# Top-32 attention on one core: the weights that are not picked are subtracted on GpSimd, and the attention loop is written out

## Chip, cores and metric

The kernel runs on 1 core of one Trainium2 chip. The metric is the device time of one execution in microseconds (us); the median of three timed runs is given. The engines are TensorE (PE), VectorE (DVE), ScalarE (ACT), GpSimd (POOL) and the DMA queues, of which SyncE (SP) issues most. Each engine works through its own list of instructions in order and waits on semaphores.

## What is computed

The reference is a gated cross-attention block followed by a mixture of experts. Only the first half of it is touched:

```python
Q = (x_text @ Wq).reshape(Bb, Tt, H, DH)
K = (x_vision @ Wk).reshape(Bb, Gg, H, DH)
scores = jnp.einsum('bthd,bghd->bhtg', Q, K) / np.sqrt(DH)
topv, topi = jax.lax.top_k(scores, K_TOP)          # K_TOP = 32 of 77
probs = jax.nn.softmax(topv, axis=-1)
attn = jnp.zeros_like(scores).at[bi, hi, ti, topi].set(probs)
attn_mean = attn.mean(axis=1)
c_t = jnp.einsum('btg,bgd->btd', attn_mean, x_vision @ Wv)
scale_in, shift_in = jnp.split(c_t @ W_film_in + b_film_in, 2, axis=-1)
x = x * (1.0 + mod_gate * scale_in) + mod_gate * shift_in
```

There are 32 batches of 128 tokens, 4 heads and 77 context rows. After this come a long convolution over the tokens, an MLP, and the experts.

## The kernel before

The attention half is a software pipeline of N = 8 steps. A step is a group of 4 batches (GROUP = 4); tokens lie on the 128 partitions. For group i the stages are, by function:

- `stats_a` (DVE, mean and variance), `rstd_a` (GpSimd, eight small operations for 1/sqrt), `norm_a` (ACT, 4 instructions into `xl`, after the fourth of the eight), `affine_a` (GpSimd: one copy of 512 columns, four multiplications of 128, two operations of 512).
- `tr_a` (PE transposes), `trev_a` (ACT), `qkv_a` (PE), `qkvev_a` and `vev_a` (ACT evictions of Q, K and of V into `V_next`), `v_a` (GpSimd moves `V_next` to `V`; `vev_a` of group i+1 waits for `v_a` of group i, and `v_a` of group i for `cT_a` of group i-1).
- `scores_a` (PE) and `s_a` (ACT, scores into `S`), one head at a time.
- `topk_a` (DVE), per head: 4 rounds. A round is 4 MAX8 (the 8 largest of 77 per token, one instruction for each batch) and 4 match_replace, which overwrite these 8 in `left` by PICKED (-3e38). After four rounds 32 values are overwritten. `left` has two buffers, used by even and odd heads. After the first round `neg_max` is made, and `exp_a` (ACT, 4 instructions of 77 columns) writes exp(S - max) of all 77 into `P`.
- `select_a` (DVE), 4 instructions per head, one head behind `topk_a`: P = (left == PICKED) * P, and their row sums go to `total`.
- `share_a` (DVE, reciprocal and one product), `weights_a` (GpSimd, A = P * share for all heads), `attnT_a` (PE: 16 products with the identity, which transpose and add up the heads), `attnTev_a` (ACT), `cT_a` (PE), `cTev_a` (ACT), `film_a` (PE, 4 pairs of matmuls, one pair for each batch; it waits for `cTev_a` of its group and for `vev_a` two groups on), `fo_a` (ACT, two evictions a batch, into `FI` and `FO`), `xin_a` (GpSimd, two operations on XIN, waits for all of FI).

The order on each engine is written by hand in `dve_a`, `pool_a`, `act_a` and `pe_a`, which are the bodies of a step. `steps_of` emits steps 0 and 1 and the last one plainly, and runs steps 2 to 6 in a hardware loop (`Fori`); `apart` and `apart_pool` put a tiny instruction into the looped body. Group i's second half (`attnT_a` and on) runs in step i+1, beside the first half of group i+2: in step i the functions get i-1, i and i+1. Between steps 0 and 1 ACT runs `kernel_out` and GpSimd `kernel_parts` (the convolution's kernel).

Of the kernel before, what the change touches and what calls it, by code (L numbers as in the profile page):

```python
# [37 lines left out]
ROUNDS = 4  # L38
# [45 lines left out]
def build(nc, t, out):  # L84
    with ExitStack() as ctx:
# [53 lines left out]
        idle = sb("idle", [1, 1])  # L139
        idle_pool = sb("idle_pool", [128, 4])  # L140
# [24 lines left out]
        top = sb("top", [128, ROUNDS, GROUP, 8])  # L165
# [37 lines left out]
        for name in """loads_first loads_kernel loads_skip kg_mag loads_mlp loads_moe x_loaded ctx_loaded bn_done consts kg_chain kg_pool kg_act  # L203
            kg_mm kern_out kern_skip kern_split kpad_written toep_loaded masks masks_clear v_moved rev rev_act rev_dve
            film_params gates_done rows_scaled xb stats_a rstd_a norm_a pool_a tr_a trev_a bias_ready qkv
            qkvev scores S_ready max_done repl_done_even repl_done_odd neg_done exp_done sel_done share_done weights attnT
# [4 lines left out]
        repl_done_of = (st.repl_done_even, st.repl_done_odd)  # L211
# [5 lines left out]
        def apart(eng, i):  # L217


            if not isinstance(i, int):  # L220
                nc.vector.memset(idle[:, :], 0.0)

        def apart_pool(i, k=0):

            if not isinstance(i, int):
                nc.gpsimd.tensor_tensor(idle_pool[:, k:k + 1], mhalf[:, 0:1], mhalf[:, 0:1], ALU.add)


        PER = dict(stats=GROUP, rstd=8, norm=GROUP, pool=7, tr=1, trev=1, bias=1, qkv=3, qkvev=3, scores=H,
                   S=H, neg=H, exp=H * GROUP, share=2, weights=1, attnT=1, attnTev=1, cT=1, cTev=1, film=GROUP, fo=GROUP, xin=2, fi=GROUP)  # L230
# [139 lines left out]
        def s_a(eng, i, h):  # L370
            wait(eng, st.scores, i, H, h + 1)
            wait(eng, st.sel_done, i, PER["exp"], (h + 1) * GROUP - PER["exp"])
            wait(eng, st.exp_done, i, PER["exp"], (h + 1) * GROUP - PER["exp"])
            nc.scalar.activation(S[:, h, :, :].rearrange("p j g -> p (j g)"), PS[:, 4 + h, 0:GG], ACT.Copy,
                                 scale=SCALE).then_inc(st.S_ready, 1)


        def topk_a(eng, i, h):
            wait(eng, st.S_ready, i, H, h + 1)
            apart(eng, i)  # L380

            l, repl_done = left[h % 2], repl_done_of[h % 2]
            for r in range(ROUNDS):
                for j in range(GROUP):
                    if r:
                        eng.wait_ge(repl_done, (r - 1) * GROUP + j + 1)
                    src = l[:, j, :] if r else S[:, h, j, :]
                    nc.vector.max(top[:, r, j, :], src).then_inc(st.max_done, 1)  # L388
                for j in range(GROUP):
                    eng.wait_ge(st.max_done, r * GROUP + j + 1)  # L390
                    src = l[:, j, :] if r else S[:, h, j, :]
                    nc.vector.match_replace(l[:, j, :], top[:, r, j, :], src, PICKED).then_inc(repl_done, 1)  # L392
                if r == 0:
                    wait(eng, st.exp_done, i, PER["exp"], (h + 1) * GROUP - PER["exp"])
                    nc.vector.tensor_scalar(neg_max[:, h, :], top[:, 0, :, 0], -1.0, None,  # L395
                                            ALU.mult).then_inc(st.neg_done, 1)
                    if h:
                        select_a(eng, i, h - 1)
            eng.sem_clear(st.max_done)


        def select_a(eng, i, h):
            wait(eng, st.exp_done, i, PER["exp"], (h + 1) * GROUP)
            eng.wait_ge(repl_done_of[h % 2], ROUNDS * GROUP)
            apart(eng, i)
# [4 lines left out]
            eng.sem_clear(repl_done_of[h % 2])  # L410
# [9 lines left out]

        def share_a(eng, i):
            wait(eng, st.sel_done, i, PER["exp"], H * GROUP)
            wait(eng, st.weights, i, 1, 0)
            nc.vector.reciprocal(share[:, :, :], total[:, :, :]).then_inc(st.share_done, 1)
            wait(eng, st.share_done, i, 2, 1)
# [5 lines left out]
        def weights_a(eng, i):  # L431
            wait(eng, st.share_done, i, 2, 2)
# [38 lines left out]
        def film_a(eng, i):  # L471
            wait(eng, st.cTev, i, 1, 1)
            last = min(i + 2, N - 1) if isinstance(i, int) else i + 2
# [15 lines left out]
        def xin_a(eng, i):  # L489
            wait(eng, st.pool_a, i, PER["pool"], 3 + GROUP)  # L490
            wait(eng, st.fi, i, GROUP, GROUP)
            apart_pool(i)
# [3 lines left out]
            apart_pool(i)  # L496
# [3 lines left out]
        def xb_a(eng, i):  # L500
            wait(eng, st.stats_a, i, PER["stats"], GROUP)
            wait(eng, st.norm_a, i, GROUP, GROUP)
            apart_pool(i, 3)
# [68 lines left out]
        def steps_of(eng, body, between=(), first=2, last=1):  # L572


            for i in range(first):
                body(eng, i, i > 0, True)
                if i < len(between):
                    between[i]()
            with eng.Fori(first, N - last) as i:
                body(eng, i, True, True)  # L580
            for i in range(N - last, N):
                body(eng, i, True, i < N - 1)
# [933 lines left out]
        def _(pool):  # L1516
# [88 lines left out]
            steps_of(pool, pool_a, (kernel_parts,))  # L1605

# [9 lines left out]
        def _(act):  # L1616
# [45 lines left out]
            steps_of(act, act_a, (kernel_out,))  # L1662

# [30 lines left out]
        def _(dve):  # L1694
# [87 lines left out]
            steps_of(dve, dve_a)  # L1782
            dve.wait_ge(st2.prep_pe, 1)
# [145 lines left out]
```

## Time and profile before

| what | us |
|---|---|
| median of 3 runs | 688.43 (687.58 to 690.77) |
| profiled execution, its own time | 689.71 |
| its span, first to last instruction | 687.9 |
| DVE busy | 488.6 (71%) |
| PE busy | 462.8 (67%) |
| POOL busy | 346.2 (50%) |
| ACT busy | 278.7 (41%) |
| attention pipeline (8 steps) | about 47.7 to 280 |

The mean granted TensorE clock is 0.792 of full speed. The shares are means over a kernel with very different stages: the attention pipeline takes about a third of the span, and what the change touches is read from that third.

### The profile page before, as it was taken

What the parts mean: (1) busy time and instruction counts of PE and PEld (TensorE: products, weight loads), DVE (VectorE), ACT (ScalarE), POOL (GpSimd) and SP (SyncE); (2) the same over time, 40 slices, a digit from 0 to 9 for tenths busy, and PEclk for the clock granted to TensorE, in tenths of its full rate; (3) what the DMA queues carried; (4) which work ended last, traced back from release to release, by engine and by line L of the source; (5) the groups of instructions that cost most, each with busy time, mean ns of one, the idle gap of its engine ahead of it and who ended that gap; (6) DMA issues with size and microseconds to landing.
All of it is one profiled execution on the core that took longest, in us unless ns stands there. A gap on an engine that the chain in (4) does not pass through costs nothing.

```text
span 687.9 us, 14472 instructions
## 1 busy us (share of the span) xinstructions
PE 462.8 (67%) x3710; PEld 336.9 (49%) x3710; DVE 488.6 (71%) x2923; ACT 278.7 (41%) x658; POOL 346.2 (50%) x438
## 2 busy tenths in 40 slices
PE   0526275577956877778576766959795767879940
PEld 0424245264553633558354442838484655757730
DVE  7948999999999999512478684756575747535538
ACT  5705264351644533321466552627261534334410
POOL 6997358374473730353322564564555656624420
PEclk9857597875878659775689876989897978989985
DMA  4000053725610000001600002020202122222137
GB/s 132 22 2 14 1 98 67 145 53 91 115 29 7 0 1 0 0 5 32 241 1 0 21 32 55 22 75 24 70 29 67 41 67 71 83 71 56 47 124 264
DMA packets 58742, 39.13 MB, mean 57 GB/s; under 512 B 40185, under 2 KB 52537, under 8 KB 58425
## 3 DMA queue, kind: packets, MB, share of 16 engines
q1 hardware_dynamic: 52912, 28.27, 16.9%
q0 software_dynamic: 4320, 8.92, 3.9%
q10 hardware_dynamic: 1448, 1.19, 0.7%
q8 instruction: 31, 0.51, 0.3%
q14 instruction: 31, 0.25, 0.1%
HBM read 26.22 MB, written 12.14 MB: 56 GB/s over the span
## 4 chain that ended last, share of the span: by engine, by line
DVE 33%; PE 28%; issue 12%; POOL 12%; DMA 8%; ACT 4%; SPq 2%; DVEq 0%; POOLq 0%; ACTq 0%
DVE top L388 8%; DVE Y L392 6%; DVE left_odd L392 5%; PE PS L745 5%; PE PS L767 3%; PE PS L1116 3%; POOL TOEP L1544 3%; DVE X L1153 2%; DMA XS<-XIN 2%; POOL YP L1144 2%; DVE Y L408 2%; PE PS L1099 2%; PE PS L1104 2%; DMA TOEP<-XS 2%; PE PS L1106 2%
## 5 line engine op out<-in xcount | busy, mean ns | idle before, releaser
L1144 POOL DMA_INDIRECT YP<-TOEP x71 | 69.2, 974 | 92.0 <-DVE TOEP L1091 57.5
L1130 DVE SCALAR_TENSOR_TENSOR TOEP<-PS,TOEP 128x512 f16<-128x512 f32 x71 | 49.1, 691 | 80.5 <-ACT TOEP L1126 80.5
L445 PE MATMUL PS<-ident,Y 128*77 128x128 f32 x256 | 45.7, 361 | 51.3 <-POOL Y L434 51.3
L914 POOL DMA_INDIRECT XS<-XIN x64 | 62.7, 979 | 24.8 <-issue 17.7
L445 PEld LDWEIGHTS PS<-ident,Y 128*77 128x77 f32 x256 | 44.2, 212 | 53.4 <-issue 48.4
L1126 ACT ACTIVATE TOEP<-PS 128x512 f16<-128x512 f32 x71 | 42.3, 596 | 54.5 <-PE PS L1106 53.4
L1106 PE MATMUL PS<-TOEP 128*128 128x128 f16 x284 | 61.8, 235 | 0.0
L1104 PE MATMUL PS<-TOEP 128*128 128x128 f16 x284 | 61.4, 235 | 0.0
L1105 PE MATMUL PS<-TOEP 128*128 128x128 f16 x284 | 60.6, 231 | 0.0
L1116 PE MATMUL PS<-TOEP 128*128 x284 | 56.2, 278 | 5.7 <-DVE TOEP L1138 4.6
L392 DVE MATCH_REPLACE8 Y<-top,Y 128x77 f32<-128x77 f32 x256 | 53.9, 220 | 0.0
L695 POOL TENSOR_TENSOR rs<-mv,mhalf 128x4 f32<-128x4 f32 x24 | 26.4, 1099 | 53.3 <-DVE mv L687 36.8
L388 DVE MAX8 top<-Y 128x8 f32<-128x77 f32 x320 | 52.0, 222 | 0.0
L1117 PE MATMUL PS<-TOEP 128*128 x284 | 51.8, 222 | 0.0
L1085 ACT ACTIVATE TOEP<-PS 128x256 f16<-128x256 f16 x71 | 27.0, 381 | 58.9 <-PE PS L1077 58.9
L745 PE MATMUL PS<-xlT,W1g 128*128 128x512 f32 x64 | 46.3, 873 | 6.5 <-ACT TOEP L752 4.4
L417 ACT ACTIVATE Y<-Y,neg_max 128x77 f32<-128x77 f32 x128 | 35.2, 348 | 32.0 <-DVE neg_max L395 32.0
L477 PE MATMUL PS<-WF,CT 128*128 128x512 f32 x64 | 45.6, 802 | 0.0
L286 ACT ACTIVATE xl<-X,rs 128x128 f32 (+1 forms) x32 | 13.2, 481 | 78.1 <-POOL rs L272 46.0
L1077 PE MATMUL PS<-ident,TOEP 128*128 128x128 f16 x142 | 21.7, 240 | 30.1 <-DMA TOEP<-XS 28.4
L752 ACT ACTIVATE TOEP<-PS,b1p 128x512 f32<-128x512 f32 x32 | 21.8, 687 | 48.8 <-PE PS L745 48.5
L392 DVE MATCH_REPLACE8 left_odd<-top,left_odd 128x77 f32<-128x77 f32 x192 | 40.5, 220 | 0.0
(279 smaller groups left out, 1393.3 us busy)
## 6 DMA issues: line engine op xcount, KB each, us to landing
TOEP<-kpad SPq DMA_DIRECT2D x8, 1024.0 KB, 9.3
TOEP<-XS SPq DMA_DIRECT2D x71, 65.0 KB, 1.9
TOEP<-in_E SPq DMA_DIRECT2D x2, 2048.0 KB, 11.2
FO<-YP SPq DMA_DIRECT2D x8, 512.0 KB, 6.6
X<-in_x SPq DMA_DIRECT2D x8, 256.0 KB, 6.5
out<-X SPq DMA_DIRECT2D x8, 256.0 KB, 3.4
YP<-TOEP POOLq DMA_INDIRECT x71, 2.3
XS<-XIN POOLq DMA_INDIRECT x64, 2.4
```

Source lines behind the costliest of these rows:

```text
L388: nc.vector.max(top[:, r, j, :], src).then_inc(st.max_done, 1)
L392: nc.vector.match_replace(l[:, j, :], top[:, r, j, :], src, PICKED).then_inc(repl_done, 1)
L445: last = nc.tensor.matmul(PS[0:G, 3, j * T:(j + 1) * T], A[:, h, j, :], ident[:, :], start=h == 0, stop=h == H - 1)
L745: nc.tensor.matmul(PS[:, 1 + c % 2, :], W1g[:, c * 128:(c + 1) * 128], hT[:, :], start=True, stop=True).then_inc(st2.up, 1)
L914: nc.gpsimd.indirect_dma_start(out=XS.ap(), out_offset=bass.IndirectOffsetOnAxis(ap=slots[:, s, n:n + 1], axis=0), in_=xrow[:, s, n % GROU ...
L1104: nc.tensor.matmul(o, w[0], x[0], start=False, stop=False, skip_group_check=True)
L1105: nc.tensor.matmul(o, w[0], x[1], start=False, stop=False, skip_group_check=True)
L1106: last = nc.tensor.matmul(o, w[1], x[0], start=False, stop=c == CH - 1, skip_group_check=True)
L1116: nc.tensor.matmul(o, h[0], E2s[:, bass.ds(e, 1), c, :], start=c == 0, stop=False, skip_group_check=True)
L1117: nc.tensor.matmul(o[:, D:], h[1], E2s[:, bass.ds(e, 1), c, 0:D], start=False, stop=c == CH - 1, skip_group_check=True)
L1130: nc.vector.scalar_tensor_tensor(out=hids_flat[:, j % HS_RING, 1, :], in0=PS[:, 4 + j % 2, :], scalar=0.0, in1=hids_flat[:, j % HS_RING, 0 ...
L1144: nc.gpsimd.indirect_dma_start(out=YP.ap(), out_offset=bass.IndirectOffsetOnAxis(ap=dest[:, j:j + 1], axis=0), in_=ys[:, j % YS_RING, :], ...
```

## The change

- `select_a` is gone. In its place `dropped_a` on ACT takes exp(left - max) of what is left after four rounds (the picked ones, at -3e38, give zero), and `drop_a` on GpSimd subtracts it from `P`, in one operation of 308 columns a head. What stays in `P` are the exponentials of the picked scores.
- The sum is taken over the 32 picked values: `dropped_a` also takes the exponentials of `top` (4 instructions of 32 columns a head) into `chosen`, and `share_a` begins with one tensor_reduce over `chosen` (512 columns to 16).
- `top` has two buffers now, by parity of the head. `topk_a` of head h waits, ahead of its first MAX8, for the top exponentials of head h-2, and ahead of its first match_replace for `drop_a` of head h-2 (heads are counted through the steps).
- The order changes on three engines. DVE starts a step with head 0 and has `stats_a` and `bias_a` of the next group after it; `share_a` of the last group comes inside head 0, after its first round. GpSimd's and ACT's lists are re-ordered as the diff shows.
- All eight steps are written out; the hardware loop, `apart` and `apart_pool` are gone.

```diff
         def topk_a(eng, i, h):
             wait(eng, st.S_ready, i, H, h + 1)
-            apart(eng, i)
-            l, repl_done = left[h % 2], repl_done_of[h % 2]
+            wait(eng, st.top_exp, i, PER["exp"], (h - 1) * GROUP)
+            l, best = left[h % 2], top[:, h % 2]
             for r in range(ROUNDS):
...
+                if r == 0:
+                    wait(eng, st.dropped, i, H, h - 1)
                 for j in range(GROUP):
                     eng.wait_ge(st.max_done, r * GROUP + j + 1)
...
                 if r == 0:
-                    wait(eng, st.exp_done, i, PER["exp"], (h + 1) * GROUP - PER["exp"])
-                    nc.vector.tensor_scalar(neg_max[:, h, :], top[:, 0, :, 0], -1.0, None,
+                    nc.vector.tensor_scalar(neg_max[:, h, :], best[:, 0, :, 0], -1.0, None,
                                             ALU.mult).then_inc(st.neg_done, 1)
-                    if h:
-                        select_a(eng, i, h - 1)
+                    if h == 0 and i > 0:
+                        share_a(eng, i - 1)
-        def select_a(eng, i, h):
-            wait(eng, st.exp_done, i, PER["exp"], (h + 1) * GROUP)
-            eng.wait_ge(repl_done_of[h % 2], ROUNDS * GROUP)
-            apart(eng, i)
-            for j in range(GROUP):
-                p = P[:, h, j, :]
-                nc.vector.scalar_tensor_tensor(out=p, in0=left[h % 2][:, j, :], scalar=PICKED, in1=p, op0=ALU.is_equal,
-                                               op1=ALU.mult, accum_out=total[:, h, j:j + 1]).then_inc(st.sel_done, 1)
+        def dropped_a(eng, i, h):
+            wait(eng, st.neg_done, i, H, h + 1)
+            wait(eng, st.picked, i, PER["exp"], (h + 1) * GROUP)
+            l = left[h % 2]
+            for j in range(GROUP):
+                nc.scalar.activation(l[:, j, :], l[:, j, :], ACT.Exp,
+                                     bias=neg_max[:, h, j:j + 1]).then_inc(st.left_exp, 1)
+            wait(eng, st.share_done, i, PER["share"], 1 - PER["share"])
+            for j in range(GROUP):
+                nc.scalar.activation(chosen[:, h, j, :].rearrange("p (r n) -> p r n", r=ROUNDS), top[:, h % 2, :, j, :],
+                                     ACT.Exp, bias=neg_max[:, h, j:j + 1]).then_inc(st.top_exp, 1)
+        def drop_a(eng, i, h):
+            wait(eng, st.left_exp, i, PER["exp"], (h + 1) * GROUP)
+            wait(eng, st.exp_done, i, PER["exp"], (h + 1) * GROUP)
+            nc.gpsimd.tensor_tensor(P[:, h, :, :], P[:, h, :, :], left[h % 2][:, :, :],
+                                    ALU.subtract).then_inc(st.dropped, 1)
         def share_a(eng, i):
-            wait(eng, st.sel_done, i, PER["exp"], H * GROUP)
+            wait(eng, st.top_exp, i, PER["exp"], H * GROUP)
+            nc.vector.tensor_reduce(total[:, :, :].rearrange("p h j -> p (h j)"),
+                                    chosen.rearrange("p h j n -> p (h j) n"), AX.X,
+                                    ALU.add).then_inc(st.share_done, 1)
...
         def dve_a(eng, i, has_prev, has_next):
+            topk_a(eng, i, 0)
             if has_next:
                 stats_a(eng, i + 1)
                 bias_a(eng, i + 1)
-            topk_a(eng, i, 0)
             topk_a(eng, i, 1)
             topk_a(eng, i, 2)
             topk_a(eng, i, 3)
-            select_a(eng, i, H - 1)
-            share_a(eng, i)
 
         def pool_a(eng, i, has_prev, has_next):
+            if has_prev:
+                drop_a(eng, i - 1, H - 1)
+                weights_a(eng, i - 1)
             if has_next:
                 rstd_a(eng, i + 1)
                 affine_a(eng, i + 1)
+            drop_a(eng, i, 0)
             v_a(eng, i)
+            drop_a(eng, i, 1)
             if has_prev:
                 xin_a(eng, i - 1)
-            weights_a(eng, i)
+            drop_a(eng, i, 2)
             xb_a(eng, i)
 
         def act_a(eng, i, has_prev, has_next):
+            if has_prev:
+                dropped_a(eng, i - 1, H - 1)
+            s_a(eng, i, 3)
+            exp_a(eng, i, 0)
+            if has_prev:
+                attnTev_a(eng, i - 1)
+            dropped_a(eng, i, 0)
             if has_next:
                 norm_a(eng, i + 1)
-            exp_a(eng, i, 0)
-            s_a(eng, i, 3)
-            if has_prev:
-                attnTev_a(eng, i - 1)
-            if has_next:
                 trev_a(eng, i + 1)
-            exp_a(eng, i, 1)
             if has_prev:
                 cTev_a(eng, i - 1)
+            exp_a(eng, i, 1)
             if has_next:
                 qkvev_a(eng, i + 1)
                 vev_a(eng, i + 1)
+            dropped_a(eng, i, 1)
+            if has_next:
                 s_a(eng, i + 1, 0)
+            if has_prev:
+                fo_a(eng, i - 1, (0, 1))
             exp_a(eng, i, 2)
             if has_next:
                 s_a(eng, i + 1, 1)
             if has_prev:
-                fo_a(eng, i - 1, (0, 1))
+                fo_a(eng, i - 1, (2, 3))
+            dropped_a(eng, i, 2)
             exp_a(eng, i, 3)
-            if has_prev:
-                fo_a(eng, i - 1, (2, 3))
             if has_next:
                 s_a(eng, i + 1, 2)
-        def steps_of(eng, body, between=(), first=2, last=1):
+        def steps_of(eng, body, between=()):
+            for i in range(N):
+                body(eng, i, i > 0, i < N - 1)
...
             steps_of(pool, pool_a, (kernel_parts,))
+            drop_a(pool, N - 1, H - 1)
+            weights_a(pool, N - 1)
...
             steps_of(act, act_a, (kernel_out,))
+            dropped_a(act, N - 1, H - 1)
...
             steps_of(dve, dve_a)
+            share_a(dve, N - 1)
```

## Rows read from the trace of the kernel before

**Rows 1.** The page's slices of the span: DVE busy and granted TensorE clock, in tenths.

```profile
DVE  7948999999999999512478684756575747535538
...
PEclk9857597875878659775689876989897978989985
```

**Rows 2.** One step: PE, PEld, DVE, ACT, POOL busy; then PEclk, DMA share, GB/s.

```profile
222.90:251.40 28.50, 23.78 (x104) 14.81 (x104) 27.66 (x247) 12.83 (x38) 15.46 (x23) 0.67 0.00 0
```

**Rows 3.** All instructions of `share_a`'s reciprocal: min/median/max ns, first and last start.

```profile
L424 DVE RECIPROCAL share<-total x8: 252/253/254, 78.3 to 279.4; 128x16 f32<-128x16 f32 x8
```

**Rows 4.** DVE in order of time, one step: start us, duration us, line, operation.

```profile
225.79 0.65 DVE L388 MAX8 top<-Y 128x8 f32<-128x77 f32 x4
226.37 0.07 DVE L392 MATCH_VALUE_LOAD Y<-top,Y 128x8 f32 x1
...
227.19 0.15 DVE L395 TENSOR_SCALAR neg_max<-top 128x4 f32<-128x4 f32 x1
227.26 0.65 DVE L388 MAX8 top<-Y 128x8 f32<-128x77 f32 x4
...
239.31 0.23 DVE L408 SCALAR_TENSOR_TENSOR Y<-left_odd,Y 128x77 f32<-128x77 f32 x1
...
239.95 0.65 DVE L388 MAX8 top<-Y 128x8 f32<-128x77 f32 x4
```

**Rows 5.** ACT in order of time, the same step.

```profile
229.24 1.65 ACT L286 ACTIVATE xl<-X,rs 128x128 f32 x4 [9.61 <-POOL rs L272]
230.79 1.09 ACT L417 ACTIVATE Y<-Y,neg_max 128x77 f32<-128x77 f32 x4
...
232.51 0.59 ACT L452 ACTIVATE AT<-PS 77x512 f32<-77x512 f32 x1 [0.31 <-PE PS L445]
233.00 0.58 ACT L323 ACTIVATE xlT<-PS 128x512 f32<-128x512 f32 x1
```

**Rows 6.** ACT, the one instruction of 32 columns: min/median/max ns.

```profile
L1660 ACT ACTIVATE dskip_up<-dskip x1: 229/229/229, 76.5 to 76.5; 128x32 f32<-128x32 f32 x1
```

**Rows 7.** Groups by line and shape, whole kernel: busy us, mean ns; idle before, releaser.

```profile
L1138 DVE TENSOR_REDUCE TOEP<-PS 128x128 f32<-128x256 f32 x71 | 29.6, 416 | 2.5 <-PE PS L1119 2.4
...
L434 POOL TENSOR_TENSOR Y<-Y,share 128x1232 f32<-128x1232 f32 x8 | 18.0, 2247 | 23.5 <-DVE share L426 23.5
...
L298 POOL TENSOR_TENSOR tmp<-tmp,row_params 128x512 f32<-128x512 f32 x8 | 10.1, 1267 | 0.7
...
L1019 DVE TENSOR_REDUCE XIN<-XIN 128x8 f32<-128x64 f32 x7 | 1.5, 220 | 0.2
```

**Rows 8.** The page's costliest groups: PE's products of `attnT_a`.

```profile
L445 PE MATMUL PS<-ident,Y 128*77 128x128 f32 x256 | 45.7, 361 | 51.3 <-POOL Y L434 51.3
```

**Rows 9.** GpSimd in order of time: `rstd_a` of step 0, then a later step.

```profile
53.93 0.20 POOL L265 TENSOR_TENSOR rs<-mv,eps 128x4 f32<-128x4 f32 x1
...
227.09 0.20 POOL L265 TENSOR_TENSOR rs<-mv,eps 128x4 f32<-128x4 f32 x1
...
231.13 0.61 POOL L293 COPY XL<-xl 128x512 f32 x1 [0.37 <-ACT xl L286]
...
236.96 1.25 POOL L353 TENSOR_TENSOR V<-V_next,ones 77x512 f32<-77x512 f32 x1
```

**Rows 10.** All engines in order of time at 253 us.

```profile
253.26 2.25 POOL L434 TENSOR_TENSOR Y<-Y,share 128x1232 f32<-128x1232 f32 x1 [0.78 <-DVE share L426]
...
254.60 0.93 DVE L395 TENSOR_SCALAR neg_max<-top 128x4 f32<-128x4 f32 x1
```

**Rows 11.** DVE in order of time: `stats_a` of group 1, in step 0.

```profile
47.66 0.87 DVE L235 BATCH_NORM_STATS2 stats<-X 128x6 f32<-128x128 f32 x4
48.45 0.36 DVE L238 BATCH_NORM_AGGREGATE mv<-stats 128x2 f32<-128x6 f32 x4
```

**Rows 12.** Busy time (columns as in rows 2), first and sixth stretch of `film_a`.

```profile
96.10:101.60 5.50, 5.45 (x12) 1.56 (x12) 5.50 (x50) 2.84 (x10) 0.00 (x0) 1.00 1.04 232
...
238.90:249.00 10.10, 10.05 (x13) 2.43 (x14) 10.10 (x96) 4.69 (x16) 0.00 (x0) 0.51 0.00 0
```

More of the change, by code:

```diff
@@ L37 @@
 GG = GROUP * G
-ROUNDS = 4
+K_TOP = 32
+ROUNDS = K_TOP // 8
 EPS = 1e-5
@@ L138, in build @@
         eps = sb("eps", [128, GROUP])
-        idle = sb("idle", [1, 1])
-        idle_pool = sb("idle_pool", [128, 4])
         taken = 0
@@ L164, in build @@
                 sb("left_odd", [128, GROUP, G])]
-        top = sb("top", [128, ROUNDS, GROUP, 8])
+        heads = FO[:, B - GROUP:B, :].rearrange("p j d -> p (j d)")
+        chosen = heads[:, 0:H * GROUP * K_TOP].rearrange("p (h j n) -> p h j n", h=H, j=GROUP)
+        top = heads[:, H * GROUP * K_TOP:H * GROUP * K_TOP + 2 * GROUP * K_TOP].rearrange(
+            "p (s r j n) -> p s r j n", s=2, r=ROUNDS, j=GROUP)
         neg_max = sb("neg_max", [128, H, GROUP])
@@ L210, in build @@
         st = type("Sems", (), S_)
-        repl_done_of = (st.repl_done_even, st.repl_done_odd)
         def sl(i):
             return bass.ds(i * GROUP, GROUP)
[L217 to L226, printed above, removed]
         PER = dict(stats=GROUP, rstd=8, norm=GROUP, pool=7, tr=1, trev=1, bias=1, qkv=3, qkvev=3, scores=H,
-                   S=H, neg=H, exp=H * GROUP, share=2, weights=1, attnT=1, attnTev=1, cT=1, cTev=1, film=GROUP, fo=GROUP, xin=2, fi=GROUP)
+                   S=H, neg=H, exp=H * GROUP, share=3, weights=1, attnT=1, attnTev=1, cT=1, cTev=1, film=GROUP, fo=GROUP, xin=2, fi=GROUP)
         def mean_var(eng, src, mvt, signal):
@@ L371, in s_a @@
             wait(eng, st.scores, i, H, h + 1)
-            wait(eng, st.sel_done, i, PER["exp"], (h + 1) * GROUP - PER["exp"])
+            wait(eng, st.picked, i, PER["exp"], (h + 1) * GROUP - PER["exp"])
             wait(eng, st.exp_done, i, PER["exp"], (h + 1) * GROUP - PER["exp"])
@@ L391, in topk_a @@
                     src = l[:, j, :] if r else S[:, h, j, :]
-                    nc.vector.match_replace(l[:, j, :], top[:, r, j, :], src, PICKED).then_inc(repl_done, 1)
+                    nc.vector.match_replace(l[:, j, :], best[:, r, j, :], src, PICKED).then_inc(
+                        st.repl_done if r < ROUNDS - 1 else st.picked, 1)
                 if r == 0:
-                    wait(eng, st.exp_done, i, PER["exp"], (h + 1) * GROUP - PER["exp"])
-                    nc.vector.tensor_scalar(neg_max[:, h, :], top[:, 0, :, 0], -1.0, None,
+                    nc.vector.tensor_scalar(neg_max[:, h, :], best[:, 0, :, 0], -1.0, None,
                                             ALU.mult).then_inc(st.neg_done, 1)
-                    if h:
-                        select_a(eng, i, h - 1)
+                    if h == 0 and i > 0:
+                        share_a(eng, i - 1)
             eng.sem_clear(st.max_done)
-        def select_a(eng, i, h):
-            wait(eng, st.exp_done, i, PER["exp"], (h + 1) * GROUP)
-            eng.wait_ge(repl_done_of[h % 2], ROUNDS * GROUP)
-            apart(eng, i)
-            for j in range(GROUP):
-                p = P[:, h, j, :]
-                nc.vector.scalar_tensor_tensor(out=p, in0=left[h % 2][:, j, :], scalar=PICKED, in1=p, op0=ALU.is_equal,
-                                               op1=ALU.mult, accum_out=total[:, h, j:j + 1]).then_inc(st.sel_done, 1)
-            eng.sem_clear(repl_done_of[h % 2])
+            eng.sem_clear(st.repl_done)
         def exp_a(eng, i, h):
@@ L431, in weights_a @@
         def weights_a(eng, i):
-            wait(eng, st.share_done, i, 2, 2)
+            wait(eng, st.share_done, i, PER["share"], PER["share"])
+            wait(eng, st.dropped, i, H, H)
             wait(eng, st.attnT, i, 1, 0)
@@ L472, in film_a @@
             wait(eng, st.cTev, i, 1, 1)
-            last = min(i + 2, N - 1) if isinstance(i, int) else i + 2
+            last = min(i + 2, N - 1)
             wait(eng, st.qkvev, last, 3, 3)
@@ L491, in xin_a @@
             wait(eng, st.fi, i, GROUP, GROUP)
-            apart_pool(i)
             z = XIN[:, sl(i), :]
@@ L570, in pe_a @@
                 scores_a(eng, i + 1, 3)
-        def steps_of(eng, body, between=(), first=2, last=1):
-            for i in range(first):
-                body(eng, i, i > 0, True)
+        def steps_of(eng, body, between=()):
+            for i in range(N):
+                body(eng, i, i > 0, i < N - 1)
                 if i < len(between):
                     between[i]()
[L579 to L582, printed above, removed]
         def rev_bank(g):
```

11 lines of the change are left out of this document (5 added, 6 removed).

## The prediction

> **What bounds the kernel now.** I read the page's slices first. DVE stands at 9 tenths from about the fourth slice to the sixteenth [rows 1]; that is the attention pipeline. The busy times by step come next: in a step of 28.5 us DVE works 27.7, PE 23.8, GpSimd 15.5 and ACT 12.8 [rows 2]. So DVE sets the pace, and the other three have room. The reciprocals of `share_a`, one a step, run from 78.3 to 279.4 us: seven intervals of 28.7 us [rows 3]. DVE's instructions in order of time give the prices. Four MAX8 take 0.58 us and four match_replace 0.82, so a round is 1.39 us, and the negated maximum costs 0.07 [rows 4]. A head of `topk_a` is 4 x 1.39 + 0.07 = 5.63 us, and `select_a` adds 0.64 [rows 4].
>
> **What the change takes off DVE.** Four `select_a` are 2.6 us a step. The sum over `chosen` comes in: tensor_reduce of 64 columns takes 0.22 and of 256 takes 0.42 [rows 7], hence 0.68 for 512. If DVE still set the pace, a step would be four heads (22.5), statistics and bias (1.4) and the share block with its wait (2.0), 25.9 us in place of 28.7. The waits of a step decide whether it does.
>
> **What it adds, on ACT and GpSimd.** An exponential of 77 columns comes every 0.25 us, four in 1.09 [rows 5]. The four of 32 columns are not in the trace. The one ACT instruction of that width takes 0.23 [rows 6], and four of 77 columns 1.09, which is the ceiling; if they overlap as the larger ones do, the floor is 0.5. I take 0.85, since the larger ones' step from start to start is mostly fixed cost. So `dropped_a` is 1.95 us a head, and ACT goes from 12.8 to about 20.6 us a step, which isn't a bound in itself. GpSimd's subtraction has 308 columns. Operations of 512 and 1232 take 1.27 and 2.25 [rows 7]; their line gives 0.99, and a line from the 0.20 of 4 columns [rows 9] to 1.27 gives 0.84. I take 0.93; GpSimd goes to about 19 us.
>
> **The chain that I expect to set the step.** `topk_a` of head 2 may not overwrite `left` before `drop_a` of head 0, and that stands in GpSimd's list behind `affine_a` of the next group. `affine_a` needs `norm_a`, which on ACT stands behind `dropped_a` of head 0, which stands behind `attnTev_a` of the last group, which needs PE's `attnT_a`, which needs `weights_a`, which needs `share_a`, now inside head 0. Before, `norm_a` stood first in ACT's list and `weights_a` needed nothing of ACT. Let T be the moment when head 3 of the last group is done on DVE. In us after T:
>
> - ACT is free at 0.3 (below), `dropped_a` of head 3 ends at 0.3 + 1.09 + 0.9 = 2.3. DVE has done its first round at 1.5 and waits 0.8.
> - Reduce 0.68 + reciprocal 0.30 + product 0.2: shares ready at 3.5. `weights_a` 2.25 [rows 7]: 5.8.
> - `attnT_a`: 45.7 us in 8 groups [rows 8], 5.7 each: 11.6 with the hand-over. `attnTev_a` holds ACT for 0.49 [rows 5]: 12.2.
> - `dropped_a` of head 0 (picked since 7.7): 14.2.
> - `norm_a` starts then, its factors having been ready since about 10.8: statistics done at 8.7, and from GpSimd's first small operation to ACT's start it is 229.24 - 227.09 = 2.15 [rows 5, 9]. From `norm_a`'s start to `affine_a`'s end it is 236.96 - 229.24 = 7.7 [rows 5, 9]: 21.9.
> - `drop_a` of head 0: 22.9. DVE has done head 1 at 14.7 and the first four MAX8 of head 2 at 15.3. It stands idle for 7.6 us.
> - Head 2 then needs 0.82 + 0.07 + 4.17 = 5.06 more, plus 0.35 for the maximum (below): 28.3. Head 3: 33.9.
>
> Head 3's own wait, for `drop_a` of head 1, is covered: V is moved at 24.1, `vev_a` ends at 24.8, ACT then does `dropped_a` of head 1, whose first half is ready at 25.8, and the subtraction ends at 26.8, ahead of 28.9. But PE's `film_a` starts only at 24.8 too, as it waits for `vev_a`. At the full clock it takes 5.5 us [rows 12] and ends at 30.3. Behind it on ACT stand the last `fo_a` (0.55), `dropped_a` of head 2 (1.95), `exp_a` of head 3 (1.0) and `s_a` (0.3): 34.1, which is the 0.3 above. Behind `xin_a` on GpSimd (2.6 us from 30.4) stands `drop_a` of head 2, done at 34.0, in time for the next step's first match_replace at T + 0.6. The second chain is thus level with the first; whatever film_a takes beyond 5.5 us lengthens the step one for one.
>
> The step is 33.9 us against 28.7. What the loop cost (no instruction there for some 0.6 us a step, and the small ones) is in the 28.7 and goes; it is inside the stall, so it earns nothing.
>
> **The maximum.** GpSimd starts `v_a` as head 2's match_replace start, and the negated maximum comes 0.9 us into its 1.25. In the trace this instruction takes 0.15 us as a rule and 0.93 where it was issued under `weights_a`: both end at 255.5 [rows 4, 10]. So I add 0.35 a step. The Trainium skill ("SBUF — State Buffer", "Who interferes with whom") has it that a tensor_scalar in a 2-port mode and a GpSimd instruction exclude each other for the whole instruction. By that rule, the trace agrees, work handed to GpSimd comes back as waits on DVE. If the maxima of heads 2 and 3 each waited for half of a 512-column operation (0.63), a step would be 0.9 us longer than I have it, 5.5 in all; with no such wait the sum would be 2 us shorter.
>
> **Ends.** Step 0: head 0 starts at 47.7 [rows 11] and ends at 53.7 with a short wait. Statistics 1.07: 54.7. GpSimd is free by then, having begun `rstd_a` at 53.93 with the statistics long there [rows 9]. `norm_a` at 56.9, `affine_a` done at 64.6, drop at 65.5, heads 2 and 3: T = 76.6. `kernel_out` and `kernel_parts` stand ahead of head 3's exponentials and subtraction, but end about 2.5 us later, within the same waits. Six steps of 33.9 bring T of step 7 to 280.0. Step 7 has no `affine_a`: head 2 waits for the top exponentials at 14.2, heads 2 and 3 end at 25.5, `dropped_a` at 27.4, the reciprocal starts at 28.2. It is the last: 308.2 against 279.4 [rows 3], 28.8 us later. What follows (reversal, convolution, MLP, experts) has its order unchanged and hangs on this point, so it shifts whole.
>
> **Film at the low clock.** The first six stretches of `film_a` before took 5.5, 5.5, 9.4, 7.2, 7.2 and 10.1 us; at a granted clock of 1.00 it is 5.5, at 0.51 it is 10.1 [rows 12], the levels of 2.4 and 1.2 GHz. The excess is 11.9 us. In a step five us longer with the same work, PE is idle more, so I can't say that the pattern stays; I take half, 6 us.
>
> **Sum.** The profiled execution took 689.7. 689.7 + 28.8 + 6 = 724.5; the median of the runs is 1.3 lower than it, hence 723.
>
> **Rivals.**
> - *DVE still sets the pace* (faster). It decides at one place: head 0's subtraction must be done 15.3 us after T, and I have it at 22.9. For it speak DVE's 9 tenths [rows 1] and the room on ACT and GpSimd; against it, that six terms on four engines would have to be 7.6 us shorter in all. Steps 1 to 6 at 25.9, step 0 at 24 and the last at 27 to its reciprocal put that at 254, 25 us earlier: 663. An outcome within 0.5% (3.4 us), about what a measurement of this kernel can tell from no change, would need a step of about 28.7, a chain 5 us shorter.
> - *Film at the low clock throughout*: 10.1 - 5.5 = 4.6 in six steps, 27.6 us instead of 6, 745; with before's pattern kept, 729. For it: three of six were under way to it; against: PE's load per us falls.
> - *All new terms at their floors, full clock*: 0.35 less for the small exponentials, twice in the chain, 0.09 for the subtraction, 0.35 for the maximum, 1.1 a step, 7 in all: 689.7 + 28.8 - 7 - 1.3 = 710. At their ceilings (1.09 twice, 0.99) it is 3 us more than 723, and with 5.5 us of waits for GpSimd 732.
>
> **Chances.** The chain as summed, half of film's excess: 0.55. Film mostly slow: 0.22. Floors and full clock: 0.12. DVE's pace: 0.08. Something between, near no change: 0.03. The likeliest gives 723; the range 706 to 742 leaves out the DVE case and the extreme of film. Faster 0.08, same 0.02, slower 0.90.
>
> **What would show it.** In the profile after: DVE idle some 7 us a step before a match_replace (L392's successor), released by GpSimd's subtraction; that subtraction directly behind `affine_a`'s last operation; ACT idle before `attnTev_a`, released by PE; reciprocals some 34 us apart; the rest of the kernel of the old length. If the subtraction ends before head 2's MAX8, the prediction is wrong in sign; if the stall is there and shorter, a term is too large; if steps differ by 4 us, film's clock did it.

## The result and the profile after

The changed kernel takes 738.25 us (median of 4 runs, 736.84 to 739.63), the kernel before 688.0 in the same series: a ratio of 1.072, 95% interval 1.068 to 1.076. It is slower by 50 us. The forecast was 723, in a range of 706 to 742. The profiled execution has a span of 735.4 us.

The page's slices, DVE busy and granted TensorE clock in tenths, answer to [rows 1]:

```profile
DVE  7867967685757676782164968484748556634438
...
PEclk9856567766767666688559988698989779889985
```

In the attention pipeline DVE is no longer at 9 tenths but mostly at 5 to 8, and the mean granted clock is lower: 0.68 from 45 to 330 us, where it was 0.75 from 45 to 280. The reciprocals of `share_a`, one a step (min/median/max ns, first and last start), answer to [rows 3]:

```profile
L426 DVE RECIPROCAL share<-total x8: 252/253/253, 79.6 to 328.6; 128x16 f32<-128x16 f32 x8
```

The seven intervals are 35.6 us long in the mean, where they were 28.7. The last one comes 49.2 us later than before; from it to the end it is 406.8 us, and was 408.5. So the whole loss lies in the attention pipeline. What DVE waited for from 45 to 345 us (us in total, times, longest). The rows name `top` and `chosen` as FO, because the changed kernel keeps both in the space of FO's last group; Y stands for `S`, `P` and the even `left`:

```profile
DVE Y L381 <- POOL Y L415: 50.9, 13, 7.3
DVE FO L375 <- ACT FO L409: 19.4, 9, 3.8
...
DVE total L421 <- ACT FO L409: 5.0, 7, 2.1
```

Two kinds of waits make it up. L381 is match_replace, held by the subtraction on GpSimd (L415), some 7 us once a step. L375 is MAX8, held by the exponentials of the picked values on ACT (L409). One step on DVE, in order of time (start, duration; in brackets the idle time before it and its releaser):

```profile
223.78 0.66 DVE L375 MAX8 FO<-Y 128x8 f32<-128x77 f32 x4 [3.70 <-ACT FO L409]
225.15 0.09 DVE L381 MATCH_VALUE_LOAD Y<-FO,Y 128x8 f32 x1 [0.71 <-POOL Y L415]
...
226.86 0.69 DVE L421 TENSOR_REDUCE total<-FO 128x16 f32<-128x512 f32 x1 [0.49 <-ACT FO L409]
227.58 0.25 DVE L426 RECIPROCAL share<-total 128x16 f32<-128x16 f32 x1
...
246.66 0.09 DVE L381 MATCH_VALUE_LOAD Y<-FO,Y 128x8 f32 x1 [6.95 <-POOL Y L415]
...
247.50 0.37 DVE L384 TENSOR_SCALAR neg_max<-FO 128x4 f32<-128x4 f32 x1
```

The same step on ACT, beside [rows 5], and on GpSimd, beside [rows 9]:

```profile
221.47 0.38 ACT L488 ACTIVATE FO<-PS 128x256 f32<-128x256 f32 x1
221.73 1.10 ACT L405 ACTIVATE Y<-Y,neg_max 128x77 f32<-128x77 f32 x4
222.73 0.94 ACT L409 ACTIVATE FO<-FO,neg_max 128x32 f32<-128x32 f32 x4
...
236.17 0.59 ACT L455 ACTIVATE AT<-PS 77x512 f32<-77x512 f32 x1 [4.60 <-PE PS L448]
236.66 1.10 ACT L405 ACTIVATE Y<-Y,neg_max 128x77 f32<-128x77 f32 x4
237.66 0.94 ACT L409 ACTIVATE FO<-FO,neg_max 128x32 f32<-128x32 f32 x4
238.50 1.63 ACT L274 ACTIVATE xl<-X,rs 128x128 f32<-128x128 f32 x4
```

```profile
228.12 2.25 POOL L437 TENSOR_TENSOR Y<-Y,share 128x1232 f32<-128x1232 f32 x1 [0.99 <-DVE share L428]
...
244.57 1.26 POOL L289 TENSOR_TENSOR XIN<-tmp,row_params 128x512 f32<-128x512 f32 x1
245.79 0.83 POOL L415 TENSOR_TENSOR Y<-Y 128x308 f32<-128x308 f32 x1
246.59 1.25 POOL L341 TENSOR_TENSOR V<-V_next,ones 77x512 f32<-77x512 f32 x1
```

Read as one line of events it is the forecast chain: weights at 228.1, PE's products until 236.1, `attnTev_a`, `dropped_a` of head 0, then only `norm_a`, the end of `affine_a`, the subtraction, and at 246.66 DVE goes on. The other half of the ring is in the first three ACT rows: `dropped_a` of head 2 (221.73) stands behind the last eviction of film (221.47), although head 2 was done on DVE at 214.4, and the next step's first MAX8 waits for it (3.70).

What the forecast had too small is `film_a`. Its six stretches of steps 1 to 6 take 8.7, 7.2, 10.2, 10.1, 10.1 and 10.1 us, beside 5.5, 5.5, 9.4, 7.2, 7.2 and 10.1 before. Three of them (columns as in [rows 2], to be read beside [rows 12]):

```profile
101.30:110.00 8.70, 8.69 (x13) 2.21 (x14) 8.70 (x76) 5.29 (x20) 0.84 (x1) 0.61 1.29 224
138.50:145.70 7.20, 7.20 (x13) 1.92 (x14) 7.20 (x64) 5.18 (x21) 0.84 (x1) 0.76 1.27 222
...
248.70:258.80 10.10, 10.10 (x14) 2.49 (x15) 8.97 (x78) 5.29 (x21) 0.83 (x1) 0.52 0.01 2
```

At a granted clock of 0.52 (the level of 1.2 GHz) it is 10.1 us. The excess over 5.5 in all is 23 us, not 6. The intervals between reciprocals follow it: 36.9, 35.6, 37.9, 37.6, 37.6 and 37.6 us, which is film plus 28.2 and 28.4 in the first two and plus 27.5 to 27.7 in the others. The seventh, of the last step, is 25.9 us.

### The profile page after: what moved, and what is told of

The parts are those of the page before. It is cut to its first block, busy times and chain, and to the rows that moved or that the text cites. A ratio compares the mean times of both kernels' runs of the same rounds, so it can differ in the third digit from the quotient of the medians.

```text
span 735.4 us, 14151 instructions
## 1 busy us (share of the span) xinstructions
PE 482.6 (66%) x3710; PEld 343.0 (47%) x3710; DVE 470.4 (64%) x2630; ACT 339.8 (46%) x914; POOL 373.2 (51%) x455
## 4 chain that ended last, share of the span: by engine, by line
PE 27%; DVE 14%; issue 7%; POOL 6%; DMA 5%; ACT 5%; SPq 1%; POOLq 0%; DVEq 0%; ACTq 0%
PE PS L747 4%; PE PS L1118 3%; POOL YP L1146 2%; DVE X L1155 2%; DMA XS<-XIN 2%; PE PS L448 2%; PE PS L1101 2%; PE PS L1106 2%; DMA TOEP<-XS 2%; PE PS L1108 2%; PE PS L769 2%; DVE stats L683 2%; PE PS L480 2%; PE PS L1107 2%; PE PS L1079 1%
## 5 line engine op out<-in xcount | busy, mean ns | idle before, releaser
L375 DVE MAX8 FO<-Y 128x8 f32<-128x77 f32 x320 | 52.1, 223 | 19.5 <-ACT FO L409 19.4
L697 POOL TENSOR_TENSOR rs<-mv,mhalf 128x4 f32<-128x4 f32 x24 | 31.1, 1294 | 46.9 <-DVE mv L689 30.1
L480 PE MATMUL PS<-WF,CT 128*128 128x512 f32 x64 | 54.6, 950 | 0.0
L381 DVE MATCH_REPLACE8 Y<-FO,Y 128x77 f32<-128x77 f32 x256 | 54.0, 222 | 0.0
L381 DVE MATCH_VALUE_LOAD Y<-FO,Y 128x8 f32 x256 | 20.0, 78 | 50.9 <-POOL Y L415 50.9
L1079 PE MATMUL PS<-ident,TOEP 128*128 128x128 f16 x142 | 21.5, 238 | 30.4 <-DMA TOEP<-XS 27.5
L381 DVE MATCH_REPLACE8 left_odd<-FO,left_odd 128x77 f32<-128x77 f32 x192 | 40.3, 218 | 0.0
```

Of the source, the lines that this page charges most:

```text
L375: nc.vector.max(best[:, r, j, :], src).then_inc(st.max_done, 1)
L381: nc.vector.match_replace(l[:, j, :], best[:, r, j, :], src, PICKED).then_inc(st.repl_done if r < ROUNDS - 1 else st.picked, 1)
L480: nc.tensor.matmul(PS[:, bank_of[j], :], CT[:, j * T:(j + 1) * T], WF[:, :], start=False, stop=True).then_inc(st.film, 1)
```

## Experiments

Theory F, made of the forecast's two chains: a step is a ring, a closed chain of waits over several engines that comes back to its start one step later, so that its length is the length of the step. Shares, weights, `attnT_a`, `dropped_a` of head 0, `norm_a`, `affine_a`, V's move and eviction, film, `fo_a`, `dropped_a` of head 2, `exp_a` of head 3, `dropped_a` of head 3, shares: 27.5 us plus film. The rival S takes the visible stall of 7 us at head 2 for the whole cause.

**Head 0's subtraction ahead of `affine_a`.**

```diff
                 rstd_a(eng, i + 1)
-                affine_a(eng, i + 1)
             drop_a(eng, i, 0)
+            if has_next:
+                affine_a(eng, i + 1)
             v_a(eng, i)
```

> The changed kernel with one move on GpSimd: the subtraction of head 0 stands ahead of the next group's affine_a, no longer behind it. Theory S (the stall of 7 us at head 2's first match_replace sets the step): it goes, six or seven times 6.9 us, and the kernel takes about 692 to 697 us. Theory F (the step is a ring: shares, weights, attnT, dropped head 0, norm, affine, V's move, V's eviction, film, fo_a, dropped head 2, exp head 3, dropped head 3, shares, 27.5 us plus film; the stall is slack that DVE would spend at the next step's start): only the subtraction's 0.83 us leaves the ring, the wait moves to the top exponentials ahead of the next step's heads, and the kernel takes 732 to 734 us.

717.85 us (ratio to before 1.045, 1.038 to 1.051): neither. What DVE waited for, and the reciprocals:

```profile
DVE FO L375 <- ACT FO L409: 45.8, 14, 5.2
...
DVE Y L381 <- POOL Y L415: 4.3, 6, 0.7
```

```profile
L426 DVE RECIPROCAL share<-total x8: 252/253/254, 78.6 to 309.7; 128x16 f32<-128x16 f32 x8
```

The stall at head 2's match_replace is gone (50.9 to 4.3 us), but 26 us of it came back as waits of MAX8 for ACT. S, which gave 692 to 697, falls. F foretold that the wait would move but gave 732 to 734. The step is 34.1 us in place of 37.6. The difference is film, which began right behind the scores (V was there 0.8 us earlier) and took 7.2 us in all six steps instead of 10.1 or 10.2 in four:

```profile
132.47 1.05 PE L354 MATMUL PS<-KT,QT 32*128 32x77 f32 x11
133.45 0.39 PE L479 MATMUL PS<-film_row,part_ones 33*128 33x512 f16 x1
133.76 1.90 PE L480 MATMUL PS<-WF,CT 128*128 128x512 f32 x2
...
139.49 1.13 PE L480 MATMUL PS<-WF,CT 128*128 128x512 f32 x2
```

37.6 less 0.83 (subtraction) less 2.9 (film) is 33.9; measured 34.1. So the ring stands, and of the 20 us gained film alone gave 13 (six stretches of 56.4 us in all became 43.0). That raised a question: why was film faster here?

**Film's evictions off the ring.** What head 2's stall waits for keeps its order and gets nothing shorter; film's last evictions and `xin_a` now even stand ahead of parts of it.

```diff
             if has_prev:
                 dropped_a(eng, i - 1, H - 1)
+            if i > 1:
+                fo_a(eng, i - 2, (2, 3))
+            if has_prev:
+                s_a(eng, i, 2)
             s_a(eng, i, 3)
...
-            if has_prev:
+            if not has_next:
                 fo_a(eng, i - 1, (2, 3))
             dropped_a(eng, i, 2)
             exp_a(eng, i, 3)
-            if has_next:
-                s_a(eng, i + 1, 2)
...
                 weights_a(eng, i - 1)
+            if i > 1:
+                xin_a(eng, i - 2)
...
-            if has_prev:
+            if not has_next:
                 xin_a(eng, i - 1)
```

> The changed kernel with ACT's evictions of film_a's batches 2 and 3 and the copy of head 2's scores moved behind the next step's dropped_a of head 3, and xin_a moved behind the next step's weights_a; in the last step the order stays. Nothing on DVE or PE is moved. Theory F: film leaves the ring, the chain through head 0's subtraction and heads 2 and 3 is next, with xin_a's 2.6 us ahead of rstd_a covered by attnT. The reciprocals come some 33.5 to 34 us apart whatever film's clock, and the kernel takes 714 to 720 us. Theory S: nothing that head 2's stall waits for is touched; 738 us.

719.12 us (1.045, 1.040 to 1.049), as F had it. The reciprocals run from 79.4 to 309.0 us. The first six intervals are 33.4, 33.7 and four of 33.9 to 34.1 us, while film takes 9.9, 10.1 and four times 8.6 to 8.7. The steps with the longest film are the shortest, so film no longer shows in the step, and what is left is the wait at head 2:

```profile
DVE Y L381 <- POOL Y L415: 46.8, 7, 7.3
...
DVE FO L375 <- ACT FO L409: 1.3, 1, 1.3
```

**Both moves.** The diff is the two above together.

> Both moves together: head 0's subtraction ahead of affine_a (as in the first experiment) and film's evictions off the ring (as in the second). Either alone left a step of 34.1 us. Theory F, by its own sums: with both rings cut the next one is shares, weights, attnT, dropped head 0, norm, affine, V's move, V's eviction, dropped head 1, its subtraction, head 3: 3.5 to shares, 23.2 to V moved, 24.9 and 25.8 to head 1's subtraction, 5.1 for what is left of head 3, so 31 us a step, DVE waiting some 4 us at head 3's first match_replace, and the kernel takes 699 to 703 us. If the two moves only overlapped (one cause), the step stays at 34 and the kernel at 718.

706.45 us (1.026, 1.022 to 1.029): the moves add up in part, as two rings would, but the kernel is 3 to 7 us longer than F's sum. The step is 32.3 to 32.5 us for a sum of 31. I had the wait at head 3's match_replace; it is at its MAX8, which needs the picked exponentials of head 1, and a second one stands at the next step's first MAX8:

```profile
227.24 0.59 ACT L334 ACTIVATE V_next<-PS 77x512 f32<-77x512 f32 x1 [1.90 <-POOL V L341]
227.74 1.09 ACT L405 ACTIVATE left_odd<-left_odd,neg_max 128x77 f32<-128x77 f32 x4
228.73 0.94 ACT L409 ACTIVATE FO<-FO,neg_max 128x32 f32<-128x32 f32 x4
```

```profile
229.77 0.66 DVE L375 MAX8 FO<-Y 128x8 f32<-128x77 f32 x4 [4.34 <-ACT FO L409]
...
237.04 0.66 DVE L375 MAX8 FO<-Y 128x8 f32<-128x77 f32 x4 [1.54 <-ACT FO L409]
```

Here `dropped_a` of head 1 stands behind `vev_a`. The wait of 1.54 is for `dropped_a` of head 2, which is still behind film's first two evictions. Both are of the same kind as the first two: a small ACT operation behind one that waits for another engine.

**Film's clock: PE's idle time filled.** Transposes of the identity, which no one reads, go into banks that the next real instructions overwrite. First 12 in the gap of 4 us between `attnT_a` and the next transposes:

```diff
-            wait(eng, st.norm_a, i, GROUP, GROUP)
             wait(eng, st.fo, i - 2, GROUP, 0)
             wait(eng, st.qkvev, i, 3, 0)
+            if i > 1:
+                for n in range(12):
+                    nc.tensor.transpose(PS[:, 0, (n % 4) * T:(n % 4 + 1) * T], ident[:, :], ident[:, :])
+            wait(eng, st.norm_a, i, GROUP, GROUP)
```

> The changed kernel with 12 transposes of the identity added on PE between attnT_a and the next group's transposes, in steps 1 to 6, into a bank that these overwrite: PE's idle 4 us there are filled. The work that counts is unchanged. Theory C (film_a runs at the low clock because PE has stood idle for 4 us ahead of the transposes, and the granted clock has not come back by then): the granted clock in the film stretches goes to 1.00, film takes 5.5 us in place of 7.1 to 10.1, each step is as much shorter, and the kernel takes 715 to 720 us. Rival (the clock in film does not hang on that gap, as before's film was also partly at the low clock with no gap): film stays at 8 to 10 us, 735 to 742 us.

738.09 us (1.070, 1.064 to 1.076), film 10.0 us in six of six. The 12 took only 1.47 us, so the run left 2.75 us of that gap and the 1.36 us ahead of film. It shows only that filling a third of the long gap changes nothing. Then 34 there, and 16 ahead of film:

```diff
             wait(eng, st.cTev, i, 1, 1)
             last = min(i + 2, N - 1)
+            if last == i + 2:
+                for n in range(16):
+                    nc.tensor.transpose(PS[:, 3, (n % 4) * T:(n % 4 + 1) * T], ident[:, :], ident[:, :])
             wait(eng, st.qkvev, last, 3, 3)
```

> The changed kernel with PE's two gaps filled: 34 transposes of the identity between attnT_a and the next group's transposes (12 of them took 1.5 us and filled a third of the gap) and 16 ahead of film_a, into a bank that film_a overwrites, where PE stood idle 1.4 us. Theory C2: the clock in film is low because PE was idle shortly before; with no idle time before it, as in the first experiment, where film began without a gap and its second half ran at 1.00, it takes 5.5 to 7.5 us in place of 8.7 to 10.1, and the kernel takes 715 to 728 us. Rival (the clock does not hang on those gaps): film stays at 9 to 10 us and the kernel at 736 to 742.

716.01 us (1.040, 1.037 to 1.043), film 5.6 us in six of six. Here PE still stood idle for 0.8 us ahead of film, waiting for V, and film ran at a granted clock of 1.00 all the same (from 234.6 to 240.2 us). And the 16 ahead of film alone:

> The changed kernel with only the short gap filled: 16 transposes of the identity between the scores and film_a. With both gaps filled film took 5.6 us and the kernel 716; with a third of the long gap filled film took 10.0 and the kernel 738. Theory C3 (the short gap alone holds the clock down, as the first experiment suggests, whose film began with no gap and took 7.2 us): film 7 to 7.5 us, the step 34.7 to 35, the kernel 722 to 727 us. Rival (the long gap decides): film 9 to 10 us, 733 to 740 us.

719.31 us (1.043, 1.040 to 1.046), better than C3 had it: film again 5.6 us in six of six. One step of this kernel on PE:

```profile
229.28 1.11 PE L305 MATMUL PS<-ident,xl 128*128 128x128 f32 x4 [4.06 <-ACT xl L274]
230.18 1.92 PE L462 MATMUL PS<-AT,V 77*128 77x128 f32 x8
231.89 1.91 PE L317 MATMUL PS<-xlT,Wq 128*128 128x512 f32 x2
233.59 0.98 PE L318 MATMUL PS<-ctx_T,Wk 96*128 96x308 f32 x2
...
237.02 1.97 PE L479 MATMUL PS<-ident 128*128 128x128 f32 x16
238.92 0.39 PE L482 MATMUL PS<-film_row,part_ones 33*128 33x512 f16 x1
239.24 1.13 PE L483 MATMUL PS<-WF,CT 128*128 128x512 f32 x2
```

After 4.06 us idle the first groups run at the low level (granted clock 0.50 from 229.3 to 233.5; 1.91 us for the product with Wq, which takes 1.02 in the kernel before), the clock comes back on the way (1.00 from 235 on), and film keeps it. In the first experiment the clock had come back in the same way and film had no gap ahead of it either, yet it fell to 0.50 inside film. What differs here is the 2 us of transposes. So the runs show what film's clock cost, about 19 us of the 50 (1.072 to 1.043), and that PE's work just ahead of film takes it back; they don't show that the idle 0.4 to 1.4 us by itself was the cause.

What DVE waited for in this kernel shows which ring is left:

```profile
DVE Y L381 <- POOL Y L415: 50.6, 13, 7.3
...
DVE FO L375 <- ACT FO L409: 2.3, 4, 1.2
```

The wait of MAX8 for ACT, which came through film, fell from 19.4 to 2.3 us, and the stall at head 2 is as it was. The mean step is 34.2 us, more than 27.5 and film's 5.6, and about the 34.1 of the ring through head 0's subtraction. That is why 23 us less of film gave only 19. With the long gap filled as well the mean step is 33.3 us in the trace; in the kernel's time the two don't separate (1.040 and 1.043, with intervals that overlap).

**The kernel before, written out.** Its `steps_of` becomes a plain loop over N, nothing else:

```diff
-            for i in range(first):
-                body(eng, i, i > 0, True)
+            for i in range(N):
+                body(eng, i, i > 0, i < N - 1)
                 if i < len(between):
                     between[i]()
-            with eng.Fori(first, N - last) as i:
-                body(eng, i, True, True)
-            for i in range(N - last, N):
-                body(eng, i, True, i < N - 1)
```

> The kernel before with nothing changed but its steps 2 to 6 written out, so that no loop and no tiny instructions are left. The loop's cost as read from the trace: some 0.6 us without an instruction on DVE at each turn and about 0.4 us for the bias's slower form. DVE sets the step, so 5 steps of 0.6 to 1.0 us less: 684 to 686 us beside 689. If the loop costs nothing, no difference.

685.14 us; 0.996 of before, 0.994 to 0.998. As expected: 3 us for the loop, where DVE sets the step. That the same part earns nothing in the changed kernel, where it falls into a wait, is argued and was not tried.

**The change's arithmetic with other lists.** Its parts are kept: the subtraction, the sum over 32, two buffers of `top`.

```diff
         def dve_a(eng, i, has_prev, has_next):
-            topk_a(eng, i, 0)
             if has_next:
                 stats_a(eng, i + 1)
+            topk_a(eng, i, 0)
+            if has_next:
                 bias_a(eng, i + 1)
...
             if has_next:
                 rstd_a(eng, i + 1)
-                affine_a(eng, i + 1)
+            elif i > 1:
+                xin_a(eng, i - 2)
             drop_a(eng, i, 0)
-            v_a(eng, i)
-            drop_a(eng, i, 1)
-            if has_prev:
-                xin_a(eng, i - 1)
+            if has_next:
+                affine_a(eng, i + 1)
+                drop_a(eng, i, 1)
+                v_a(eng, i)
+            else:
+                v_a(eng, i)
+                drop_a(eng, i, 1)
             drop_a(eng, i, 2)
+            if not has_next:
+                xin_a(eng, i - 1)
+            elif i > 1:
+                xin_a(eng, i - 2)
             xb_a(eng, i)
...
+            if i > 1:
+                fo_a(eng, i - 2, range(GROUP))
+            if has_prev:
+                s_a(eng, i, 2)
             s_a(eng, i, 3)
             exp_a(eng, i, 0)
+            if has_next:
+                norm_a(eng, i + 1)
+            dropped_a(eng, i, 0)
             if has_prev:
                 attnTev_a(eng, i - 1)
-            dropped_a(eng, i, 0)
             if has_next:
-                norm_a(eng, i + 1)
                 trev_a(eng, i + 1)
+            exp_a(eng, i, 1)
             if has_prev:
                 cTev_a(eng, i - 1)
-            exp_a(eng, i, 1)
             if has_next:
                 qkvev_a(eng, i + 1)
-                vev_a(eng, i + 1)
             dropped_a(eng, i, 1)
+            exp_a(eng, i, 2)
             if has_next:
                 s_a(eng, i + 1, 0)
+                vev_a(eng, i + 1)
+                s_a(eng, i + 1, 1)
...
```

> The changed kernel with its parts kept and the lists written anew: DVE takes the statistics first; ACT has norm_a ahead of dropped_a of head 0 and of attnTev_a; GpSimd has head 0's subtraction ahead of affine_a and head 1's ahead of V's move; film's evictions and xin_a move one step on. Theory F and the sum of DVE's work: no ring is longer than DVE's own 25.9 us, DVE is busy over 90% of a step, the reciprocals come 25.7 to 26.5 us apart, and the kernel takes 665 to 676 us, faster than before. Rival (the subtractions on GpSimd and its lock on DVE's small operations, or some wait of 3 us that I have not seen, hold it at 28.7 or more): 685 us or more.

670.77 us (0.974 of before, 0.968 to 0.981): faster than both kernels, by 2 to 3% than the one before, of which the missing loop is 0.4%. It comes from the arithmetic of the change: DVE's own sum of 25.9 us a step is about what comes out. Its reciprocals, and one step's busy times (columns as in [rows 2]):

```profile
L426 DVE RECIPROCAL share<-total x8: 252/253/254, 77.6 to 260.4; 128x16 f32<-128x16 f32 x8
```

```profile
155.40:181.50 26.10, 20.98 (x115) 13.84 (x111) 26.03 (x209) 19.82 (x71) 19.19 (x24) 0.80 0.52 97
```

26.1 us, DVE busy for 26.0 of them. The first six intervals are 26.1 or 25.5 us, and most of that difference is one small instruction: in the steps of 26.1 the negated maximum of head 2 ends with GpSimd's subtraction and takes 0.82 us in place of 0.15.

```profile
173.29 0.83 POOL L415 TENSOR_TENSOR Y<-Y 128x308 f32<-128x308 f32 x1 [2.11 <-ACT Y L405]
173.33 0.82 DVE L384 TENSOR_SCALAR neg_max<-FO 128x4 f32<-128x4 f32 x1
```

**And PE filled there too.** The same lines ahead of film, with 20 transposes.

> The reordered kernel (670.8 us) with 20 transposes of the identity on PE in the 2 to 2.7 us ahead of film_a. There film takes 7.1 to 10.2 us but lies on no ring. If what film's clock costs hangs on its place in a ring alone, film gets shorter and the time stays within 1 us or two of 670.8, at the most 3 us less through the last two groups, whose film is on the path. If the clock is worth as much here as in the changed kernel (22 us for 23 us of film), the kernel takes 655 to 660 us.

667.85 us (0.969 of before, 0.966 to 0.972), the fastest here. Film falls from between 7.1 and 10.2 us to 5.6, 19 us in six stretches, and the time by about 3 us. The intervals of the two ratios overlap, so the 3 us are no more than indicated. The same cure was worth 19 us where film lay on the ring.

## Why the prediction held, and where it was off

- *DVE no longer sets the pace, because of the waits*: right. The stall is where it was put, at head 2's first match_replace, released by GpSimd's subtraction straight behind `affine_a`, 6.9 to 7.3 us long for a forecast of 7.6.
- *The chain expected to set the step*, through this stall and heads 2 and 3: 33.9 us forecast, 34.1 where a run left it alone. But it did not set the step here. The second chain, through film, did, at 35.6 to 37.9 us; the 3.70 us that DVE waited for ACT at the start of a step are about the distance between the two (37.6 less 34.1).
- *The terms of the chain*: small exponentials 0.85 a head, measured 0.84 to 0.85 from their start to the start of ACT's next instruction; subtraction 0.93, measured 0.83; reduction 0.68, measured 0.69; the wait ahead of it 0.8, measured 0.5, behind a MAX8 that had itself waited. From `weights_a`'s start to the subtraction's end I had 19.4 us, the trace has 18.5.
- *The first step*: head 3 was to be done at 76.6, which with the forecast's 3.0 to the end of the reduction puts the reciprocal at 79.6, and there it came.
- *The maximum*: 0.35 added for GpSimd's lock. In the trace it takes 0.37 in place of 0.15, under V's move: 0.22 more. The rule of the Trainium skill ("SBUF — State Buffer", "Who interferes with whom") agrees with these rows. Its price in the changed kernel is small, 0.22 us at head 0 and at head 2 of a step. Where DVE sets the pace it counts in full, as the rows at 173.3 us of the reordered kernel show.
- *The second chain, through film*: right in its make-up, as the two one-sided moves show, each of which left about 34 us a step. It was forecast as 28.4 us plus film and measured 28.2, 28.4 and four times 27.5 to 27.7 plus film.
- *Film's clock*: here the sum failed. The term that was mis-sized is the last one, half of before's excess, 6 us. It measured 23. The reason given, that PE would be idle more, was no reason for a smaller term: here film ran slower, and work put into PE's idle time ahead of it made it faster. That is 17 us too little. The other terms come out 3 us too long in the four steps of film plus 27.5 to 27.7 and 0.7 too short in the last step, so the last reciprocal comes 14.4 us later than forecast, and what follows it was 1.7 us shorter. With film at the high level the kernel takes 719.3, where the forecast without film's term is 717; there the other chain, of 34.2 us, sets the step.
- *The rival "film at the low clock throughout"*, 745 us at a chance of 0.22: it lies nearer to 738 than 723 does. It had 27.6 us for film's excess where 23 came, four of six stretches being wholly at the low level. That 738 falls into the range is owed to a range that reached to 742, and not to the term that stood in the sum.
- *The sign's rival*: DVE's pace gave 663. The reordered kernel, with the same arithmetic and DVE busy all through its steps, reached 671. So what kept the changed kernel from that pace is the order of its lists, and not what was added to ACT and GpSimd.
- In the experiments my own account was not exact either: in the first I held film's length fixed, and it fell; in the third I left out the waits of MAX8 for ACT.

## What to carry to other kernels

An operation moved off the busiest engine is worth what the moved-to queues let it be: look for the first consumer of its result, and for everything that stands ahead of it in that queue, and sum the ring over the engines before counting what the busiest engine saves. A long stall in the profile is not the size of the gain: here removing it moved 26 of its 46 us to another wait; count the rings, and take one member out of each. Where a matmul group lies on such a ring, the clock it is granted counts until the next ring takes over: here it was 19 us, and the same cure gave 3 where the group lay on no ring.

## What the runs showed of the hardware

- Film's length in the changed kernel went with PE's idle time just ahead of it: 0.36 us idle, 7.2 us long; 0.54, 8.7; 0.73, 10.2; 1.35, 10.1 (granted clock 0.76, 0.61, 0.51, 0.52). With the 16 transposes ahead of it, film took 5.6 us in all six, even after a gap of 4 us that had ended some 10 us earlier. The gap alone does not decide it. With no gap film took 7.2 us (first experiment); behind 0.8 us, with both gaps filled, 5.6. In the kernel before it took 5.5 us behind 1.03 and 0.84 us and 10.1 behind 0.74. In the reordered kernel, where no 4 us gap comes first, it took 7.1 to 10.2 us behind gaps of 1.9 to 2.7 us, and not the longest behind the longest gap. What decides the clock stays open.

```profile
138.48 0.37 PE L479 MATMUL PS<-film_row,part_ones 33*128 33x512 f16 x1 [0.36 <-ACT V_next L334]
...
173.37 0.58 PE L479 MATMUL PS<-film_row,part_ones 33*128 33x512 f16 x1 [0.73 <-ACT V_next L334]
...
248.67 0.58 PE L479 MATMUL PS<-film_row,part_ones 33*128 33x512 f16 x1 [1.36 <-ACT V_next L334]
```

The same instruction in the kernel with both gaps filled, still behind 0.78 us without work, takes 0.39 us:

```profile
234.64 0.39 PE L485 MATMUL PS<-film_row,part_ones 33*128 33x512 f16 x1 [0.78 <-ACT V_next L337]
```

- A transpose of the identity takes 0.11 to 0.12 us from start to start, in rows of 12 to 34.
- DVE's negated maximum (four columns) takes 0.15 us alone. Where it started under one of GpSimd's two-input operations of 308 to 1232 columns, it ended with it, and took 0.37 us under V's move, 0.82 under a subtraction, 0.93 under `weights_a` [rows 10]. Once in the reordered kernel it started within 0.01 us of a subtraction (121.73 us) and took 0.15.
- An ACT instruction of 32 columns with a bias from memory comes every 0.21 us, four fifths of what 77 columns take (0.25): the small exponentials are nearly as dear as the large ones.
